# Expert tokens normalised, transposed and routed in part during attention; a shared-expert piece ahead of the last attended values

## The diff under test

- During attention, VectorE takes the statistics of images 0, 1 and 2 in the fourth unit of the next image. GpSimd computes their inverse square roots by a first guess from the bits and three refinements (14 dependent small steps for an image), normalises their tokens and stores the rows. ScalarE and VectorE do this only for the last image, as before.
- TensorE transposes images 0 and 1 in units 12 and 18, computes the logits of tiles 0 to 3 in unit 20, and transposes image 2 after the last unit. Half an image pair of the first shared gate and up product stands ahead of the last `attend`.
- The logits come in three parts (tiles 0-3, 4-5, 6-7), and VectorE takes the two best of each part from the logits themselves. The weights come from one Exp of the difference of the two best, later.
- Slot arithmetic is in floats with rounding constants, the tables of comparison are 16-bit, and the product with the pair numbers is VectorE's instead of GpSimd's.
- Half of a second shared product stands ahead of `slot_tokens`, half behind it.

```diff
+LOGIT_PARTS = (range(0, 4), range(4, 6), range(6, NT))
+LAST = range(NT - 2, NT)
...
# GpSimd
-            for t in range(NT):
-                pool.wait_ge(S["xhat2_ready"], t + 1)
...
+            for b in range(B - 1):
+                tiles = slice(2 * b, 2 * b + 2)
+                root = rstd[:, tiles]
+                pool.wait_ge(S["mv2"], 2 * b + 2)
+                refine(nc.gpsimd.tensor_scalar(spread, meanvar[:, tiles, 1], EPS, None, ALU.add))
+                refine(nc.gpsimd.tensor_scalar(root.bitcast(I32), spread.bitcast(I32), -0.5, GUESS, ALU.mult, ALU.add))
+                for _ in range(REFINE):
+                    refine(nc.gpsimd.tensor_tensor(square, root, root, ALU.mult))
+                    refine(nc.gpsimd.tensor_tensor(square, square, spread, ALU.mult))
+                    refine(nc.gpsimd.tensor_scalar(square, square, -0.5, 1.5, ALU.mult, ALU.add))
+                    refine(nc.gpsimd.tensor_tensor(root, root, square, ALU.mult))
+                for t in range(2 * b, 2 * b + 2):
+                    nc.gpsimd.tensor_scalar(xhat2[:, t, :], tok[:, t, :], meanvar[:, t, 0:1], rstd[:, t:t + 1],
+                                            ALU.subtract, ALU.mult).then_inc(S["xhat2_ready"], 1)
+                for t in range(2 * b, 2 * b + 2):
+                    pool.wait_ge(S["xhat2_ready"], t + 1)
+                    store_rows(t)
...
-            pool.wait_ge(S["is_tile_ready"], 1)
-            nc.gpsimd.tensor_tensor(id_tile, is_tile, pair_id.unsqueeze(2).broadcast_to([128, NT * TOPK, 32]), ALU.mult).then_inc(S["id_tile_ready"], 1)
# ScalarE
-            deviations(NORM_PARTS[0], "mv2", "std2")
-            for b in range(B - 1):
-                tokens_for_experts(b)
-            deviations(NORM_PARTS[1], "mv2", "std2")
...
+                if u == 0 and b >= 2:
+                    tokens_for_experts(b - 2)
+            tokens_for_experts(2)
+            act.activation(warm, eps_col, ACT.Sqrt)
+            deviations(LAST, "mv2", "std2")
+            act.activation(warm_silu, eps_col, ACT.Silu)
+            shared_silu(0)
+            tokens_for_experts(3)
+            shared_silu(1)
...
# VectorE
+            def top_two(part):
...
+                for t in tiles:
+                    put(vec.max(top[:, t, :], logits[:, t, :]))
...
+                vec.tensor_tensor(member[:, sl], chosen[:, sl, 0, :], chosen[:, sl, 1, :], ALU.add).then_inc(S["member_ready"], 1)
...
-                if u == 3 and b == B - 1:
-                    statistics(NORM_PARTS[0], "stats2", "mv2", lambda t: dve.wait_ge(S["attn_ready"], t // 2 + 1))
+                if u == 3 and b:
+                    statistics(range(2 * b - 2, 2 * b), "stats2", "mv2", lambda t: dve.wait_ge(S["attn_ready"], t // 2 + 1))
+                    if b == B - 1:
+                        top_two(0)
             normalise(3 * B - 1)
-            normal(NORM_PARTS[0], xhat2, 0, "std2", "rstd2", "xhat2_ready")
             add_attention(B - 1)
...
+            normal(LAST, xhat2, 0, "std2", "rstd2", "xhat2_last")
+            top_two(1)
...
+            shared_hidden(0)
+            top_two(2)
...
# TensorE, in the loop of the 24 units and behind it
+                if u == 0 and b >= 2:
+                    tokens_for_experts(b - 2)
+                if u == 2 and b == B - 1:
+                    gate_logits(0)
...
+            tokens_for_experts(2)
+            pe.wait_ge(S["exp_ready"], SPAN - 1)
+            shared_gate_up(0, range(0, 1))
             attend(3 * B - 1)
-            for b in range(2):
-                tokens_for_experts(b)
-            project_out(B - 1)
-            tokens_for_experts(2)
...
+            project_out(B - 1, range(0, 2))
+            gate_logits(1)
+            project_out(B - 1, range(2, 3))
+            shared_gate_up(0, range(1, 2))
+            tokens_for_experts(3)
+            shared_gate_up(1, range(0, 1))
+            gate_logits(2)
+            shared_gate_up(1, range(1, 2))
+            rank_and_count()
+            base()
             pe.wait_ge(S["attn_ready"], B)
-            rank_and_count()
-            pe.wait_ge(S["norm_ready"], 12)
-            base()
             shared_gate_up(2)
+            pe.wait_ge(S["hid_s_ready"], 2)
+            shared_gate_up(FC, range(0, 1))
             slot_tokens()
-            pe.wait_ge(S["hid_s_ready"], 1)
-            shared_gate_up(FC)
+            tile_experts()
+            shared_gate_up(FC, range(1, 2))
```

More of the change, by code:

```diff
@@ L58 @@
 EPS = 1e-5
+ROUND = 1.5 * 2 ** 23
+GUESS = float(0x5f3759df)
+REFINE = 3
 HALVES = (range(0, NT // 2), range(NT // 2, NT))
-NORM_PARTS = (range(0, NT - 2), range(NT - 2, NT))
+LOGIT_PARTS = (range(0, 4), range(4, 6), range(6, NT))
+LAST = range(NT - 2, NT)
 QK = QUADS * 128
@@ L63 @@
 FILL_SET = 2
-MEMBER_STEP = 5 + 2 * NT + 3
 def constants():
@@ L187, in program @@
         o_sb = carve(2 * 3 * N).rearrange("p (s j n) -> p s j n", s=2, j=3)
+        after_o = at[0]
         by_query = carve(N)
@@ L202, in program @@
         w_raw = carve(3 * C).rearrange("p (m n) -> p m n", m=3)
+        xhat_start = at[0]
         xhat = carve(NT * C).rearrange("p (t c) -> p t c", t=NT)
+        after_xhat = at[0]
         carve(0, MAIN - 4 * C)
@@ L206, in program @@
         bproj = carve(C)
[L209 to L214, removed]
+        x2T = carve(B * 2 * N, x_base).rearrange("p (b k n) -> p b k n", b=B, k=2)
+        xhat2 = xhat
+        hid_s = carve(FC * 512, after_xT).rearrange("p (f n) -> p f n", f=FC)
+        assert at[0] <= after_o
+        is_part = carve(NT * TOPK * 64, after_o).bitcast(F16).rearrange("p (s q) -> p s q", s=NT * TOPK)
+        assert at[0] <= xhat_start
+        silu_s = [carve(512, after_xhat), carve(512)]
         weight = carve(NT * TOPK).rearrange("p (t k) -> p t k", t=NT)
@@ L220, in program @@
         tile_used = carve(32)
-        temporary = at[0]
-        logit = carve(NT * E).rearrange("p (t e) -> p t e", t=NT)
-        prob = carve(NT * E).rearrange("p (t e) -> p t e", t=NT)
+        half_words = carve((128 + 32 + NT * TOPK) // 2).bitcast(F16)
+        iota_h, first_slot_h, pair_id_h = half_words[:, 0:128], half_words[:, 128:160], half_words[:, 160:]
+        spread = carve(2)
+        square = carve(2)
         small = carve(NT * 4).rearrange("p (s t) -> p s t", s=4)
@@ L231, in program @@
         slot_f = carve(NT * TOPK)
[L232 removed]
+        slot_round = carve(NT * TOPK)
+        part_h = carve(NT * TOPK // 2).bitcast(F16)
+        base_h = carve(NT * TOPK // 2).bitcast(F16)
+        over = at_slot.rearrange("p t k e -> p (t k e)")[:, 0:128]
         pair_i = carve(32).bitcast(I32)
         spare = carve(32)
[L235 to L240, removed]
         padded = carve(64).bitcast(BF16)
         ended = carve(32).bitcast(BF16)
[L243 to L244 removed]
+        is_tile = carve(NT * TOPK * 16).bitcast(F16).rearrange("p (s q) -> p s q", s=NT * TOPK)
         id_tile = carve(NT * TOPK * 16).bitcast(F16).rearrange("p (s q) -> p s q", s=NT * TOPK)
+        assert at[0] <= MAIN - 4 * C
         xg = carve(2 * C, x_base + B * 2 * N).rearrange("p (s c) -> p s c", s=2)
@@ L304, in shared_banks, with logit_bank @@
         def shared_banks(u):
-            return ((1, 3), (0, 2), (6, 7), (1, 3), (0, 2), (1, 3))[u]
+            return ((2, 3), (0, 1), (6, 7), (1, 3), (0, 2), (1, 3))[u]
         def x2T_bank(b):
-            return bank[b == 1]
+            return bank[7 if b < 2 else 5]
+        def logit_bank(part):
+            return bank[6 if part == 2 else 4][:, 0:NT * E].rearrange("p (t e) -> p t e", t=NT)
         def max_banks(n):
@@ new lines, in _, with store_rows, refine @@
+            nc.gpsimd.tensor_scalar(iota_h, iota, -1.0, None, ALU.mult).then_inc(S["tables_ready"], 1)
+            nc.gpsimd.tensor_scalar(first_slot_h, iota[:, 0:32], float(TILE), None, ALU.mult).then_inc(S["tables_ready"], 1)
+            nc.gpsimd.tensor_copy(pair_id_h, pair_id).then_inc(S["tables_ready"], 1)
+            def store_rows(t):
+                pool.dma_start(xhat_rows[128 * t:128 * t + 128, :], xhat2[:, t, :]).then_inc(S["xhat2_stored"], 16)
+            refined = [0]
+            def refine(instruction):
+                refined[0] += 1
+                instruction.then_inc(S["refined"], 1)
+                pool.wait_ge(S["refined"], refined[0])
@@ L458, in _ @@
+            for i, t in enumerate(LAST):
+                pool.wait_ge(S["xhat2_last"], i + 1)
+                store_rows(t)
             pool.wait_ge(S["xhat2_stored"], 16 * NT)
@@ L599, in _ @@
                     values(b + 1)
-            deviations(NORM_PARTS[0], "mv2", "std2")
-            for b in range(B - 1):
-                tokens_for_experts(b)
-            deviations(NORM_PARTS[1], "mv2", "std2")
[L604 to L609, removed]
+                if u == 0 and b >= 2:
[7 more added lines that the diff above has]
+            shared_silu(1)
+            act.wait_ge(S["gap_ready"], 1)
```

(154 more changed lines are left out.)

28 lines of the change are left out of this document (11 added, 17 removed).

## The program it belongs to

```python
x = conv(x)                                   # FFT, two small layers, inverse FFT
t = to_tokens(x)                              # [4, 256, 192]
t = t + attn(ln(t))                           # 12 heads of 16
y = ln(t)                                     # layer norm, no scale
shared = (silu(y @ swg) * (y @ swu)) @ swd    # 192 -> 384 -> 192
probs = softmax(y @ w_gate + expert_bias)     # 16 experts
topk_p, topk_i = top_k(probs, 2)
topk_p = topk_p / sum(topk_p)
routed = sum over the two chosen e of topk_p * (silu(y @ wg[e]) * (y @ wu[e])) @ wd[e]
t = t + shared + routed
```

## Baseline

| | before |
|---|---|
| time, median of 3 runs | 265.21 us |
| the profiled execution's own time | 264.59 us |
| its span | 262.8 us |
| TensorE busy | 235.8 us (90%) |
| VectorE busy | 150.4 us (57%) |
| ScalarE busy | 116.9 us (44%) |
| GpSimd busy | 58.9 us (22%) |
| TensorE's share of the chain that ended last | 82% |
| mean granted TensorE clock | 0.959 |

### Its profile

How to read it: one execution, slowest core, us unless ns; L and a number is a source line. 1 busy time by engine, 2 the same in 40 slices (tenths; PEclk the granted TensorE clock), 3 DMA queues, 4 the chain that set the end, 5 groups by cost and what they waited for, 6 DMA issues and landing times.

```text
span 262.8 us, 5764 instructions
## 1 busy us (share of the span) xinstructions
PE 235.8 (90%) x1992; PEld 151.6 (58%) x1992; DVE 150.4 (57%) x334; ACT 116.9 (44%) x209; POOL 58.9 (22%) x67
## 2 busy tenths in 40 slices
PE   2999998799999999794998859999999999999872
PEld 2989865556576576462885326455555556555271
DVE  0229576566676676686202883556665656656173
ACT  0362155345535535433313112765755755755313
POOL 7000040000000000001310054255644654651100
PEclk9999999999999999997785988999999999999999
DMA  7935899999600000006510001112112111120164
GB/s 183 236 89 161 239 287 364 312 266 265 170 2 0 2 0 2 0 4 182 178 32 0 0 0 30 32 47 62 45 45 60 46 45 59 46 45 30 48 210 120
DMA packets 25044, 25.91 MB, mean 99 GB/s; under 512 B 5759, under 2 KB 23743, under 8 KB 25023
## 3 DMA queue, kind: packets, MB, share of 16 engines
q1 hardware_dynamic: 20894, 20.44, 28.0%
q0 software_dynamic: 2304, 4.72, 6.3%
q10 hardware_dynamic: 1824, 0.47, 0.9%
HBM read 22.18 MB, written 3.44 MB: 98 GB/s over the span
## 4 chain that ended last, share of the span: by engine, by line
PE 82%; DVE 9%; ACT 4%; issue 2%; DMA 1%; POOL 1%
PE grid L1315 10%; PE grid L1126 9%; PE bank L1343 8%; PE grid L1322 6%; PE grid L1204 5%; PE bank L1065 4%; PE bank L1155 4%; PE bank L1331 3%; PE bank L1140 3%; PE bank L1023 3%; PE bank L1068 2%; PE grid L975 2%; DVE main L735 2%; PE grid L1101 2%; PE grid L1208 2%; PE bank L1111 2%
## 5 line engine op out<-in xcount | busy, mean ns | idle before, releaser
L735 DVE TENSOR_REDUCE main<-grid 128x4 f32<-128x1024 f32 x24 | 29.3, 1224 | 22.0 <-PE grid L1101 22.0
L914 DVE COPY main<-main 128x1152 f32 x41 | 31.4, 766 | 16.9 <-issue 14.7
L626 ACT ACTIVATE main<-down_all 128x576 f32 x42 | 28.5, 684 | 26.9 <-PE bank L1343 25.9
L595 ACT ACTIVATE main<-grid 128x1024 f32<-128x1024 f32 x24 | 24.4, 1023 | 27.9 <-PE grid L1126 27.9
L1315 PE MATMUL grid<-main 128*64 128x384 f32 x160 | 29.7, 488 | 0.3 <-DVE main L898 0.3
L1126 PE MATMUL grid<-main 32*128 32x256 f32 x192 | 26.9, 400 | 1.2 <-ACT main L595 1.2
L1101 PE MATMUL grid<-main 32*128 32x256 f32 x192 | 26.2, 400 | 1.1 <-ACT main L553 1.1
L472 POOL DMA_INDIRECT pair_rows<-main x19 | 20.3, 1068 | 29.0 <-DVE main L904 29.0
L464 POOL DMA_INDIRECT main<-xhat_rows,main x21 | 22.6, 1074 | 17.9 <-PE bank L1303 15.6
L454 POOL DMA_DIRECT2D xhat_rows<-main x8 | 4.5, 574 | 88.5 <-DVE main L724 88.5
L1343 PEld LDWEIGHTS bank<-main 128*64 128x64 f32 x228 | 16.1, 136 | 12.2 <-ACT main L626 8.9
(11 more groups left out here) (181 smaller groups left out, 372.9 us busy)
## 6 DMA issues: line engine op xcount, KB each, us to landing
down_all<-wd SPq DMA_DIRECT2D x16, 288.0 KB, 5.3
main<-wg SPq DMA_DIRECT2D x16, 192.0 KB, 4.1
main<-wu SPq DMA_DIRECT2D x16, 192.0 KB, 3.9
main<-wg SPq DMA_DIRECT2D x16, 96.0 KB, 4.0
main<-wu SPq DMA_DIRECT2D x16, 96.0 KB, 4.0
main<-pair_rows SPq DMA_DIRECT2D x8, 192.0 KB, 4.3
main<-x SPq DMA_DIRECT2D x1, 768.0 KB, 7.9
xhat_rows<-main POOLq DMA_DIRECT2D x8, 96.0 KB, 3.0
```

The costliest lines, as they stand in the source:

```text
L595: act.activation(probs[:, quad % 2, 2 * (n % 2):2 * (n % 2) + 2, :, :].rearrange("p h k n -> p h (k n)"), grid[:, score_banks(n), :], ACT. ...
L626: act.activation(w_dn[:, p, h, :], dn_e(expert(t, h)), ACT.Copy).then_inc(S["w_dn_ready"], 1)
L735: vec.tensor_reduce(negmax[:, g % QUADS, :, col:col + 33:32].rearrange("p q h -> p h q"), grid[:, max_banks(n), :].rearrange("p h (q n) -> ...
L914: vec.tensor_copy(w_gu[:, p, h, :], gu_e(expert(t, h))).then_inc(S["w_gu_ready"], 1)
```

## On the chip

Change in run time: -2.8%.

The kernel after took 257.86 us (median of four runs, 256.58 to 258.44) against 265.25 us before, measured beside it. The ratio is 0.9715, with a 95% interval of 0.9671 to 0.9758: faster by 7.4 us. The profiled execution took 257.77 us, its span is 256.0 us, and the mean granted clock rose from 0.959 to 0.979.

A forecast was written before the change was run, and what follows sets the result against it. TensorE was taken to set the pace, by waiting from 113 to 124 us and a lowered clock from 135 to 143, then chains through VectorE and GpSimd. Terms 3 + 2 + 3 - 1 = 7 us saved: 258.2 us, range 254.0 to 262.0.

The forecast's parts named there:

- Choice of experts: From the end of the logits to the base matmul: 6.93 us before, an estimated 4 after, so 3 us saved.
- Behind the base: From base matmul to first expert's transposes, 13.5 us: GpSimd's 3.03 us product goes to VectorE, shared work fills in; 2 saved.
- Slow stretch: TensorE from 135 to 143 us, busy at a granted clock of 0.52: fewer idle holes should spare some; 3 us saved.
- Hole ahead of the last attended values: TensorE's 4.16 us hole shrinks little: it waits for GpSimd, about 4.4 us after the third batch's statistics; nothing saved.
- the four tiles' logits inside attention: Inside the last attention batch: they lengthen it by about 3 us (an estimate), which is saved behind it.
- The strongest rival: GpSimd steps take 1 us, not 0.25; transposes wait some 10 us longer, clock falls, end near 268 us; chance of slower 0.10.
- Extra work inside attention: VectorE's extra statistics inside attention cost 1 us.

## Looking back

### Why the prediction was right, and where its terms were off

The prediction was 258.2 us, and the kernel took 257.86, 7.4 us less than before. The sum held, but through terms that were off in both directions and partly balanced: that it came out within 0.4 us of the 7 us forecast is in part luck.

**The main cause.** The gain has two nearly equal parts. With the routing half of the change alone (no softmax ahead of the choice, slots in floats, 16-bit tables, the pair product on VectorE, half a shared product ahead of the slot matmuls) the kernel before took 261.34 us, 3.5 us less than 264.88. With the preparation half alone (three images normalised, transposed and given logits in and around attention, the old routing kept) it took 261.51 us, 3.4 us less. Together that is 6.9 of 7.4 us. Seen from TensorE, the span lost 3.4 us of idle time (27.0 to 23.6 us) and 3.4 us of busy time for the same work (235.8 to 232.4), because less of it ran at the lower clock. With either half alone its busy time stays (235.6 and 235.7 us): each half removes waiting and leaves a lowered clock elsewhere, from 136 to 146 us with the routing alone and from 147 to 154 us with the preparation alone.

**The sum by stretches.** In the profiled executions: the third image's projection ends 0.39 us later, from the end of the third image's projection to the end of the last logits 2.10 saved, logits to base 3.39 saved, base to first expert 3.27 saved, the rest 1.57 lost. That is 6.80, the difference of 262.8 and 256.0.

**Choice of experts (predicted 3 us saved by dropping the softmax and six of eight tiles): the size was right, but half of the cause was left out.** From the last logits to the base matmul it took 6.93 us before and 3.54 after (140.24 to 143.78). In the kernel before two things ended together there: VectorE's softmax and choice at 146.80 us, and TensorE's second shared product, at a lowered clock, at 146.73 us. The forecast counted only the first. With the routing half alone only 0.8 us of the saving shows, since that product holds TensorE until 147.1 us there; it needs both halves.

**Behind the base (predicted 2 us saved by moving GpSimd's product and filling its place with shared work): mechanism in part, too small.** It was 13.50 us before and 10.23 after. Moving GpSimd's product of 3.03 us to VectorE gave only 1.0 us up to the slot matmuls (6.28 to 5.26). In the kernel before it ran beside VectorE's long comparison of 2.27 us and ended only 0.9 us behind it (155.02 and 154.11 us), so little more could be won; and VectorE now does the product (0.69 us) ahead of that comparison. From the slot matmuls to the first expert's transposes 2.3 us came (7.22 to 4.97), from the half of the shared product that now stands ahead and from a full clock. After that the chain ends in the gather's DMA (2.97 us).

**Slow stretch (predicted 3 us saved because of fewer holes, that is, less waiting of TensorE): the stretch went, but holes as its cause are not shown.** The kernel before had TensorE at the lower clock from about 122 to 128.5 us and from 135 us on; the second of these is gone, and the first now lasts from 119 to 129 us. By the mean granted clocks, 0.959 and 0.979, about 21.6 us of the span lay at the lower level before and 10.8 us after (an estimate: twice the share missing to 1.00, times the span). But no hole stood ahead of the late fall in the kernel before, where TensorE had been busy in all of the 11.00 us up to 135.00, nor ahead of the fall in the kernel after, where it had been busy in all of the 4.25 us up to 119.00. Only the early fall in the kernel before came with a hole: 1.24 us of work in the 5.00 us from 119 to 124. With the four tiles' logits in two runs instead of one the kernel took 254.31 us; so 2 to 3.5 us still lay in this place, about half of them as full clock and half as an earlier start of GpSimd. Together with the hole, the front part saved 2.1 us rather than 3. What lowers the clock stays open.

**Hole ahead of the last attended values (predicted 4.4 us behind the statistics, nothing saved): little saved, but the wait was under-sized.** From the end of the statistics to the normalised tokens it is 6.1 us (118.68 to 124.79). The steps were nearly right, 0.28 us against an estimated 0.25. The two rows of 192 columns take 1.01 us each, not 0.43: scaling by columns from an operation with two tensors and 1536 columns was the error. With one refinement instead of three the kernel took 255.44 us, so eight of the fourteen steps cost about 2.4 us. The forecast also took the four tiles' logits inside attention for neutral, about 3 us added there and saved behind. They take 2.34 us, and the statistics wait behind them: with these logits moved out of that place GpSimd started 2.3 us sooner (1.75 instead of 4.02 us behind the third image's projection). TensorE's idle time between that projection and the end of the slow stretch did fall, from 4.16 to 1.99 us, but its work there ran at 0.50. The strongest rival, steps of 1 us each and an end near 268 us, did not come.

**Extra work inside attention (predicted 1 us lost): not seen.** The third image's projection ended 0.39 us later. But two variants whose code is the same as that of the kernel after up to there ended it at 113.81 and 113.95 us instead of 114.75, so 0.39 us cannot be told from scatter.

**Not foreseen: 1.57 us lost from the first expert's transposes on.** The loop's code is the same. In the kernel after TensorE waits in it four times for ScalarE's copy of the hidden columns (line below: waiter and releaser, us in total, times, longest); in the kernel before there is no such wait.

```profile
PE bank L1420 <- ACT main L681: 1.3, 4, 0.4
```

These waits go with about 1 us of the loss. The two variants that show them four times as well (the shared piece behind the last attended values; one refinement) take 101.9 us from the first expert's transposes to the end, like the kernel after (102.0), and that with six tiles' logits in one run, which shows none, takes 101.1. Why ScalarE is late there stays open.

**The shared piece ahead of the last attended values** brought nothing that can be measured: behind them the kernel took 258.31 us, with an interval that overlaps.

### What to carry to other kernels

When a chain behind a late input is shortened, ask at each of its joints what else holds the next engine: here the shorter choice paid 0.8 us alone, and 3.4 us once the preparation had cleared TensorE's queue. Work moved to a slow engine is priced with that engine's own rate for that operation; fourteen steps of 0.28 us were foreseen, the two passes of 1.01 us were not. Work put into a wait can lengthen it: four tiles' logits, put where TensorE had been idle, held up the start of the chain for which TensorE then waited. And where TensorE's clock has two levels, a rearrangement can move a slow stretch instead of removing it: with the preparation half alone the one from 135 us on was gone, and another stood from 147 to 154 us. So read the granted clock in the place where the work now stands.

### What the runs showed of the hardware that was not expected

- The clock fell to 0.50 without a hole ahead of it: TensorE was busy for all of 114.75 to 119.00 us, with four tiles' narrow logits in it, and stood at 0.50 from there to 129 us. With those logits in two runs of two tiles, one ahead of the third image's projection and one behind the transpose that VectorE's statistics wait for, it kept 1.00 across 119 to 123 us with only 1.42 us of work; GpSimd's chain and its wait also moved in that kernel, so the logits are not shown to be the cause. The Trainium skill, "TensorE: Matmul & The Clock Gate", section "What's actually happening", says that lowered is the default and that recent activity of the array releases it. With six tiles' logits in one run behind the last attended values the trace agrees: the clock fell during 2 us without a matmul (119 to 121 us); the two cases just named show that the busy time of the records does not by itself tell when it falls.
- The comparison of 128 x 2048 on VectorE took 2.28 us with 16-bit tables and 2.27 us with 32-bit ones: nothing gained. The Trainium skill, "VectorE: DVE Perf Modes", section "What auto-detection actually checks", asks, for two results at a time from an operation with two tensors, that all tensors be 16-bit with step one. Both inputs here are repeated along a dimension, one of them in the innermost, and the trace agrees: the 16-bit form was no faster.
- GpSimd took 1.01 us for a row of 192 columns with two scalars per partition, and about 0.2 us for each step of two columns.
